# One copy of the first attention's keys, and score matmuls on 64 rows each

### What is the reference?

```python
def attn_a(h, Wqkv, Wo):                      # h = layernorm(x), (4, 512, 512)
    qkv = h @ Wqkv                            # 512 -> 32*16 + 16 + 16
    q = qkv[..., :512].reshape(B, S, 32, 16)
    k, v = qkv[..., 512:528], qkv[..., 528:]
    scores = einsum('bqhd,bkd->bhqk', q, k) * 16 ** -0.5
    scores = where(causal, scores + slopes[:, None, None] * (pos_k - pos_q), -1e30)
    attn = einsum('bhqk,bkd->bqhd', softmax(scores), v)
    return attn.reshape(B, S, 512) @ Wo

x = x + attn_a(layernorm(x), Wqkv, Wo)
x = x + ffn(layernorm(x), c1, c2, w1, w2t)
x = x + attn_b(layernorm(x), wq, wk, wv, wo)
x = x + ffn(layernorm(x), c1, c2, w1, w2t)
```

### What was edited?

The keys become one tile of 128 partitions by 512, with the keys of the first half on partitions 0 to 63 and the same keys on 64 to 127. The two memsets of the zero parts and the waits for them are gone. In the pass for the maxima a matmul takes 64 rows of the queries and of the keys; both halves' banks are claimed first, then the halves alternate head by head, and both masks follow. In the attention a score matmul takes the 64 rows of its half, in the old order. The space that is left over is put into a tile that nothing uses, so that every other tile stays where it was.

```diff
-        keys = sb("a_keys", [P, 2, S], F32R)
+        keys = sb("a_keys", [P, S], F32R)
...
-        sb("a_more_space", [P, 2 * DT * NLIVE - 5 * D - 32])
+        sb("a_more_space", [P, 2 * DT * NLIVE - 5 * D - 32 + S])
...
-                    e.wait_ge(cleared, 2)
...
-                for half in range(2):
-                    to, full = work.fill(e, ("max", t, i, half))
-                    for h in range(nh):
-                        e.matmul(to[:, h * n:(h + 1) * n], qa[:, nh * i + h, live(t)], keys[:, half, 0:n],
+                banks = [work.fill(e, ("max", t, i, half)) for half in range(2)]
+                for h in range(nh):
+                    for (to, _), rows in zip(banks, HALVES):
+                        e.matmul(to[:, h * n:(h + 1) * n], qa[rows, nh * i + h, live(t)], keys[rows, 0:n],
                                  start=h == 0, stop=False, skip_group_check=True)
+                for to, full in banks:
                     by_head = to[:, 0:nh * n].rearrange("p (h k) -> p h k", h=nh)
                     e.matmul(by_head[:, :, t * P:n], identb[:, :], below[:, 0:nh, :], start=False, stop=True,
                              skip_group_check=True).then_inc(full, 1)
...
-                    mm = e.matmul(sbank[half][:, :], keys[:, half, cols(kt)], qa[:, 4 * j:4 * j + 4, live(t)],
+                    rows = HALVES[half]
+                    mm = e.matmul(sbank[half][:, :], keys[rows, cols(kt)], qa[rows, 4 * j:4 * j + 4, live(t)],
                                   start=True, stop=kt != t, skip_group_check=True)
...
-                e.wait_ge(cleared, 2)
-                for half, rows in enumerate((slice(0, R_BIAS), slice(64, 64 + R_BIAS))):
-                    e.activation(keys[rows, half], rows_k[rows, :], ACT.Copy, scale=AD ** -0.5).then_inc(k_high, 1)
+                for rows in (slice(0, R_BIAS), slice(64, 64 + R_BIAS)):
+                    e.activation(keys[rows, :], rows_k[rows, :], ACT.Copy, scale=AD ** -0.5).then_inc(k_high, 1)
...
-            for half, rows in enumerate(HALVES):
-                e.memset(f32(keys[rows, 1 - half]), 0.0).then_inc(cleared, 1)
-                e.wait_ge(cleared, half + 1)
```

More of the change, by code:

```diff
@@ L484, in program @@
         q_landed = sems("0 1 2 3", "a_q_landed")
-        m_high, m_low, masks_ready, cleared = sems("m_high m_low masks_ready keys_cleared", "a_")
+        m_high, m_low, masks_ready = sems("m_high m_low masks_ready", "a_")
         m_landed = {t: sem(f"a_max_landed{t}") for t in LIVE}
@@ L880, in k_a @@
                 e.wait_ge(k_high, 2)
-                for half, start in enumerate((R_QHI2, 64 + R_QHI2)):
+                for start in (R_QHI2, 64 + R_QHI2):
                     rows = slice(start, start + AD)
-                    e.scalar_tensor_tensor(keys[rows, half], rows_k[rows, :], AD ** -0.5, f32(keys[rows, half]), ALU.mult,
+                    e.scalar_tensor_tensor(keys[rows, :], rows_k[rows, :], AD ** -0.5, f32(keys[rows, :]), ALU.mult,
                                            ALU.subtract).then_inc(k_low, 1)
@@ L1415, in _ @@
             for half, rows in enumerate(HALVES):
-                e.dma_start(f32(keys[rows.start + R_BIAS:rows.stop, half]), k_dram[half]).then_inc(k_rows_back, 16)
+                e.dma_start(f32(keys[rows.start + R_BIAS:rows.stop, :]), k_dram[half]).then_inc(k_rows_back, 16)
             e.wait_ge(q_rows_in, 16)
```

### What does the profiler show before the change?

One profiled execution on the slowest core, in us unless ns is written; L12 is line 12 of the kernel. 1 busy time (PEld: TensorE's weight loads), 2 busy tenths in 40 slices (PEclk: granted clock), 3 DMA queues, 4 the chain that ended last, 5 costly groups with the idle time before them and its releaser, 6 DMA issues.

```text
span 523.4 us, 7522 instructions; the slowest of 8 cores (519.3 to 523.4 us)
## 1 busy us (share of the span) xinstructions
PE 442.8 (85%) x2596; PEld 362.2 (69%) x2596; DVE 346.6 (66%) x740; ACT 267.6 (51%) x564; POOL 207.6 (40%) x120
## 2 busy tenths in 40 slices
PE   1665899998887999977977999999999988657786
PEld 1554554444336988865977998999899977546675
DVE  5224968786662475756556776777778775679993
ACT  3310255666852124525268778786877775613331
POOL 2400413330000015872275665856776721132750
PEclk9996889999997699977989999999999999879989
DMA  8599800000000168700331335324322121313411
GB/s 250 76 104 159 310 1 3 1 3 2 0 1 1 41 198 249 246 6 35 109 94 44 102 102 159 101 82 140 88 85 72 48 75 40 121 40 88 155 41 41
DMA packets 14946, 45.99 MB, mean 88 GB/s; under 512 B 1852, under 2 KB 4220, under 8 KB 14604
## 3 DMA queue, kind: packets, MB, share of 16 engines
q1 hardware_dynamic: 14908, 45.51, 32.2%
HBM read 42.52 MB, written 1.38 MB: 84 GB/s over the span
## 4 chain that ended last, share of the span: by engine, by line
PE 55%; DVE 20%; ACT 10%; issue 9%; DMA 4%; POOL 1%; SPq 0%; DVEq 0%; ACTq 0%
PE bank L543 40%; PE bank L598 3%; PE bank L619 2%; PE bank L637 2%; DVE hidden_low L987 2%; PE bank L793 2%; ACT probs L1249 2%; ACT a_probs L1153 2%; DVE a_max L903 2%; DVE is_max L964 2%; DMA a_queries<-a_q_part_low 2%; DVE is_max L956 1%; DVE first_max L965 1%; DVE block_max L955 1%; DMA a_queries<-a_max_low 1%
## 5 line engine op out<-in xcount | busy, mean ns | idle before, releaser
L1315 POOL TENSOR_TENSOR w_low<-w_raw,w_high 128x1024 fp32r<-128x1024 f32 x14 | 34.0, 2432 | 140.5 <-ACT w_high L1206 140.5
L903 DVE TENSOR_REDUCE a_max<-bank 128x1 f32<-128x384 f32 (+2 forms) x80 | 46.1, 630 | 18.4 <-PE bank L601 18.0
L1328 POOL TENSOR_TENSOR rope_straight<-rope_straight,rope_crossed 128x512 f32<-128x512 f32 (+1 forms) x24 | 35.0, 1458 | 46.3 <-DVE rope_crossed L1016 46.3
L1153 ACT ACTIVATE a_probs<-bank 128x512 f32<-128x512 f32 x72 | 39.1, 597 | 26.1 <-PE bank L619 19.0
L1320 POOL TENSOR_TENSOR w_low<-w_raw,w_high 128x1024 fp32r<-128x1024 f32 x14 | 35.2, 2522 | 34.2 <-ACT w_high L1210 34.2
L598 PE MATMUL bank<-a_keys,a_queries 128*128 128x256 f32 (+2 forms) x96 | 36.0, 468 | 10.8 <-DMA a_queries<-a_q_part_low 5.9
L1344 POOL TENSOR_TENSOR b_wq_low<-b_wq_raw,b_wq_high 128x1024 fp32r<-128x1024 f32 x16 | 38.9, 2434 | 10.6 <-ACT b_wq_high L1267 10.6
L543 PE MATMUL bank<-w_high,hidden_high 128*128 128x512 f32 x70 | 30.4, 434 | 11.0 <-DVE hidden_low L987 10.8
L543 PE MATMUL bank<-z_high,w_high 128*128 128x256 f32 (+2 forms) x120 | 39.5, 329 | 0.0
L543 PE MATMUL bank<-z_low,w_high 128*128 128x256 f32 (+2 forms) x120 | 39.1, 326 | 0.0
L543 PE MATMUL bank<-z_high,w_low 128*128 128x256 f32 (+2 forms) x120 | 38.9, 324 | 0.0
(11 more groups left out here) (171 smaller groups left out, 1387.2 us busy)
## 6 DMA issues: line engine op xcount, KB each, us to landing
w_raw<-in_w SPq DMA_DIRECT2D x28, 512.0 KB, 4.8
b_wq_raw<-in_wq_b SPq DMA_DIRECT2D x16, 512.0 KB, 3.6
b_wo_raw<-in_wo_b SPq DMA_DIRECT2D x16, 512.0 KB, 3.6
b_wk_raw<-in_wk_b SPq DMA_DIRECT2D x8, 256.0 KB, 3.4
b_wv_raw<-in_wv_b SPq DMA_DIRECT2D x4, 512.0 KB, 5.4
a_queries<-a_q_part_high SPq DMA_DIRECT2D x8, 192.0 KB, 8.0
x<-in_x SPq DMA_DIRECT2D x4, 256.0 KB, 5.1
a_wq_raw<-in_wq_a SPq DMA_DIRECT2D x1, 1024.0 KB, 8.4
```

Source lines behind the costliest of these rows:

```text
L903: e.tensor_reduce(mx[:, t % 2, to:to + nh], by_head, AX.X, ALU.max).then_inc(free, 1)
L1153: e.activation(pf[:, (u + half) % 8], sbank[half][:, :], ACT.Exp).then_inc(exp_done, 1)
L1315: e.tensor_tensor(of_pair(w1l, i, W1_PAIRS), of_pair(w1r, i, W1_PAIRS), f32(of_pair(w1h, i, W1_PAIRS)), ALU.subtract).then_inc(w1_low, 1)
L1328: e.tensor_tensor(here, here, rb[:, r % 2, 0:width], ALU.add).then_inc(roped, 1)
```

### What were the times without the change?

| | |
|---|---|
| time, median of 3 runs | 527.23 us (526.44 to 528.94) |
| span of the profiled execution | 523.4 us (cores: 519.3 to 523.4) |
| PE busy | 442.8 us, 85% of the span |
| DVE busy | 346.6 us, 66% |
| ACT busy | 267.6 us, 51% |
| POOL busy | 207.6 us, 40% |
| median granted clock of the dies | 0.950 and 0.949 |
| score matmuls of the maxima, L598 | 96, 36.0 us busy |
| score matmuls of the attention, L619 | 72, 30.4 us busy |

### Did it help?

The edit cost 2.6% of the run time.

The changed kernel took 539.81 us (539.29 to 543.12, 4 runs) against 527.38 us (526.44 to 528.94, 4 runs): a ratio of 1.0262, 95% interval 1.0213 to 1.0311. It is slower by 12.4 us in the medians and by 13.8 us in the ratio. The prediction was 521.7 us, with a range up to 528.

The account below looks back on a forecast made before the run. TensorE was taken to limit from 66 to 108 us: 9.5 us of its work removed, 4.5 us counted as saved, plus 1 us from 108 to 152 us. So 527.2 - 5.5 = 521.7 us, range 515.5 to 528.

Parts of the forecast that it names:

- From 66 to 108 us TensorE is what limits: Stretch from 66 to 108 us: TensorE busy 40.7 of 42.0 us, VectorE 32.1, ScalarE 23.9; 4.5 us saved there.
- If they run side by side, one of the two costs nothing: Maxima pass: paired 64-row half matmuls overlap; about 16 pairs at 0.29 us and 8 shorter at 0.23 give 6.4 us.
- the whole 0.29 us of an old score: Maxima pass: 0.29 us of the chain per 512-column score matmul, taken as the saving for each of about 16 pairs.
- Some 15 score pairs ... give another 3: Attention scores, 66 to 108 us: some 15 pairs at an estimated 0.2 us save another 3 us of TensorE.
- the sum: Whole kernel: 527.2 us less 5.5 us saved, 4.5 us by 108 us and 1 us from 108 to 152, gives 521.7.
- the first tile's maxima, before 66 us: Stretch from 40 to 66 us: bound by VectorE's reductions and waits for transfers, not TensorE; no change expected.
- The strongest way to the other side: Halves don't overlap, VectorE starved 0.1 us in each of 40 pairs: 531 us; slower by over 0.5% was given 0.11.

### Why was the prediction wrong?

The main cause of the loss of 12 to 14 us is twofold. A 64-row score matmul, put between 128-row matmuls, leaves its weight load and that of the matmul behind it open, which cost 5.5 us in the three attention stages at full clock. And the 64-row form came with a lower TensorE clock, which cost those stages another 5.5 us on the mean of the 8 cores. With 64 rows put into the attention's scores alone the kernel lost 1.84% (1.11 to 2.57), with 64 rows in the pass for the maxima alone 0.62% (0.32 to 0.92); together 2.46%, and the whole change lost 2.62%.

- **"From 66 to 108 us TensorE is what limits."** That held: it was busy 40.7 of 42.0 us before, and what was lost there was lost with TensorE busy. It held for the loss, not for the gain.
- **"If they run side by side, one of the two costs nothing."** This is the step that failed. They ran side by side, as forecast: a pair of 512 columns took 0.43 us, and so did one such matmul alone. But that is twice the 0.21 us of the columns, because nothing hid the load. With two masks a pair took 0.65 us, where before two matmuls with their masks took 0.72 us: the gain was 0.07 us a pair and not 0.29. In the kernel with 64 rows in the maxima alone, the second tile's stage at full clock took 32.9 us, against 32.8 before. The prediction had taken the whole 0.29 us of an old score for what a packed one would save, though its columns are 0.21 us of it, and had put the load of the new form at nothing.
- **"Some 15 score pairs ... give another 3."** The sign was wrong. On the diagonal a score is followed by its 128-row mask, and the two took 0.75 us (0.43 and 0.32) instead of 0.46, 24 times. With TensorE's waits filled, the three attention stages took at full clock 17.7, 32.7 and 35.4 us before and 19.8, 34.8 and 36.7 us after: 5.5 us more. With only the off-diagonal scores on 64 rows they took 17.8, 33.0 and 36.0 us, so 4.5 us of it belong to the diagonal, and off it too 64 rows gained nothing: 1.0 us was lost. The Trainium skill has the rule under TensorEngine Tiling (Array Packing), Key Properties: changing the tiling mode, not just the tile, drains TensorE. The trace agrees: at 1.2 GHz a pair's load and its 384 columns took 0.29 and 0.32 us one after the other, and the mask's load began only then, 0.61 us after the pair.
- **The clock was not in the sum at all.** The sum took the first tile's maxima, before 66 us, as a stretch where nothing happens; after the change all 8 cores were at 1.2 GHz from 36 to 39 us on without a break, until 74 to 90 us. In one profiled execution of each kernel, the first attention stage took 24.5 us instead of 19.1 on the mean of the cores, the second 34.9 instead of 32.8 and the third 38.8 instead of 35.4: 11.0 us, of a mean span that grew by 12.5 us. Of these, 5.5 us are what the stages lost at full clock; the other 5.5 us go with the clock, 3.4 us in the first stage and 2.1 us in the third, where it fell on two cores (to 43.7 us at 0.80 on core 4, the slowest). The stretch behind, whose instructions are untouched, took 23.0 instead of 22.1 us, but it ranged over 21.0 to 24.1 us by core in the kernel before, so that the 2.3 us that core 0 lost there can't be put down to the change.
- **The strongest way to the other side** was named as halves that don't overlap, with VectorE starved by lumps of two banks, 531 us. They did overlap, and the new order alone, on 128 rows, left the time where it was (ratio 0.9998, 0.9964 to 1.0033), though it cost 0.7 us in each of the first two stages at full clock.

The clock alone isn't the cause either: with TensorE's waits filled, one core of the changed kernel had the full clock in all three attention stages and still took 5.5 us more there. In that kernel the clock's share mostly moved: the first stage fell to 19.8 us on 7 of the 8 cores, but on 6 of them the third took 44.8 us or more at 0.77 or less, instead of 36.7, and the kernel took 539.25 us. What stays open is why the clock falls with the 64-row form while TensorE is busy. The new order alone doesn't bring it about (full clock in the first two stages on all 8 cores). It also comes where only off-diagonal scores have 64 rows, on three of the cores in the first stage (0.79 on core 4, 21.8 us instead of 17.8). Whether the 64-row matmuls themselves do it or the time spent in uncovered loads, no run here tells apart.

### What carries over to other kernels?

The zero-padded operand that fills the array was the cheaper form here, as most of its weight loads hid behind the matmuls ahead. Before such an operand is halved, count how often the narrow form will meet a full-height matmul, and charge load plus columns at each meeting. Two narrow pairs in a row took 0.44 us, as one pair of twice the columns did, so longer runs of narrow matmuls, masks included, may pay; no kernel here had them. And where TensorE's clock in a stretch is already below 1.00, treat a change of the matmuls' shape as a change of the clock, and read it by core and stage before the time is explained otherwise.

### What did the runs show of the hardware?

- Two 64-row matmuls on different rows and into different banks share the time of one: at 2.4 GHz a pair of 512 columns took 0.43 us, as one alone did; a pair of 384 columns at 1.2 GHz took 0.61 us with its 0.29 us load, not 0.93 us (0.29 + 2 x 0.32).
- TensorE can be busy throughout a stage and still be granted 1.2 GHz for much of it: 28.33 of 28.80 us busy on core 4, with a clock of 0.56.
- Filling TensorE's waits with full-height matmuls kept the clock full in the first attention stage at no cost in time (ratio 1.0009, 0.9982 to 1.0036), and bought nothing either: that stage went from 19.1 to 17.7 us on core 0, but began 1.5 us later.
- Loads of full-height matmuls do hide behind running full-height ones. The Trainium skill says, in TensorE: Matmul & The Clock Gate, Part 3, The mechanism, that a load overlaps with running matmuls only where the row group differs; the same section also has loads pulled ahead where they go into a background weight buffer. The trace of the kernel before differs from the first and agrees with the second, and the measurement decides: in its query projection, matmuls of 384 columns on all 128 rows started 0.17 us apart with loads of 0.19 us each:

```profile
25.04 0.34 PE L543 MATMUL bank<-z_high,a_wq_high 128*128 128x384 f32 x1
25.04 0.19 PEld L543 LDWEIGHTS bank<-z_low,a_wq_high 128*128 128x128 f32 x1
25.21 0.34 PE L543 MATMUL bank<-z_low,a_wq_high 128*128 128x384 f32 x1
```
